# Splitting the weights of a transformer stack inside the program instead of ahead of it

## The chip, the cores and the metric

One NeuronCore of a Trainium2 chip runs the whole program. The metric is the time on the device in microseconds, median over the runs. The engines are TensorE (PE), VectorE (DVE), ScalarE (ACT), GpSimd (POOL), and SyncE (SP), which here only issues DMAs.

## What is computed

Eight sequences of 256 rows by 128 go through four blocks. Blocks 0 and 2 have two attentions of 16 heads of 64 (to themselves, then to a context of width 96) and a gated feed-forward; block 1 has a causal and a cross attention of 16 heads of 8 and a feed-forward; block 3 has one cross attention of 16 heads of 8 and a feed-forward. The core of the reference, shortened:

```python
def _attn(xq, xc, Wq, Wk, Wv, Wo, bo):            # blocks 0 and 2
    q, k, v = xq @ Wq, xc @ Wk, xc @ Wv           # to 16 heads
    attn = softmax(einsum('bnhd,bshd->bhns', q, k) * scale)
    return einsum('bhns,bshd->bnhd', attn, v).reshape(B, N, 1024) @ Wo + bo
x = _attn(_ln(x, g1, b1), _ln(x, g1, b1), Wq1, Wk1, Wv1, Wo1, bo1) + x
x = _attn(_ln(x, g2, b2), context, Wq2, Wk2, Wv2, Wo2, bo2) + x
x = _geglu_ff(_ln(x, g3, b3), Wp, bp, Wf, bf) + x
```

## The kernel before

Everything is held in float32, and projections are made more exact by splitting both operands into two parts: `hi`, the value rounded to the format that TensorE reads (`float32r`), and `lo`, what is left. The helper `three` multiplies hi by lo, lo by hi and hi by hi into one bank. A weight is split by one ScalarE copy (`hi`, L971) and one VectorE operation `raw * scale - hi` (`lo`, L1094).

**Order of the work.** Four sequences (slots s = 0 to 3) are in flight, in two rounds. A round has seven phases p, one for each attention: phases 0, 1, 4, 5 are *big* (heads of 64), 2, 3, 6 are *small* (heads of 8). For every phase and sequence there are eight units, one for each pair of heads; 448 units in all. One loop over steps i runs the same list on all engines, unit i in step i, so that a big step has, for TensorE: the turn of the weights of unit i-2, first head (`turn_p`, L891, into the bank `ps_w`), scores of unit i (L814), the turn for the second head, the projection of unit i+1 (`project`, L639 to L641, also `ps_w`), the output of unit i-3 (L910). For VectorE, in this order: `keep_output` (`ot`, L1245), `keep_pt` for the first head (`pt<-ps_w`, L1241), `row_max` for the first head (`negmax`, L1213), `over_sum` (`rden`, L1237), the pieces of slot 2i, `keep_pt` for the second head, `row_max` for the second head, the pieces of slot 2i+1. For ScalarE: exponentials of the first head (L1019), pieces of slot 2i, `keep_qk` (L1050), exponentials of the second head, pieces of slot 2i+1. For GpSimd: `normalise` of both heads (`pr<-pr,rden`, L1277).

**Pieces** are all the rest: `in` (take a sequence in), `xn`, `h`, `ht` (normalise, turn, split the activations), `v`, `q`, `k`, `gate`, `up`, `ff`, `f`, `y`, `bias`, ... The function `plan` gives each a slot, two slots to a step, greedily by due time; every engine runs its part of a piece in that slot. The semaphores are tallies (`Tally`) that count a whole engine's pieces in that order, so an engine always runs in order.

**Weights.** `qk_ring` holds the parts of Wq and Wk for two big phases, `wv_ring` those of Wv for one; the other weights are resident. The program has a head (L565 to L585, L964 to L971, L1091 to L1096): SP brings 25 whole matrices one after another into `areas` borrowed from `v`, `ot` and `ft`; ScalarE and VectorE split them; the parts for the rings are stored to DRAM (`qk_scratch`, `wv_scratch`) and fetched from there when a ring place comes free (L601, L609, L610). TensorE starts only when all are split:

```python
            pe.wait_ge(raw_used, len(jobs))
```

Of the kernel before, what the change touches and what calls it, by code (L numbers as in the profile page):

```python
# [128 lines left out]
SEP = {"y": 3, "f": 3, "in": 3, "xn": 2, "h": 1, "ht": 2, "gate": 2, "up": 2, "ff": 2, "odt": 2, "oT": 2}  # L129


def plan():
# [19 lines left out]
    def inputs_of(p, s, ht):  # L152

        at = 2 * first[p, s]
        if PHASES[p][2]:
            ht["due"] = at - 4
            for j in range(4):
                put("v", [ht] if PHASES[p][1] else [], lo=at - 11, due=at + (1 if j < 2 else 8), p=p, s=s, j=j, h=ht)
            return
        for kind, j, due in (("k", 0, -4), ("q", 0, -4), ("v", 0, 0), ("k", 1, 2), ("q", 1, 2)):  # L160
            put(kind, [ht], lo=at - (11 if kind == "v" else 16), due=at + due, p=p, s=s, j=j, h=ht)
# [3 lines left out]
    def after_phase(p, s, e, x):  # L165
# [13 lines left out]
        if layer in (0, 2):  # L179
            gates = [put("gate", [ht], layer=layer, s=s, j=j, h=ht) for j in range(2)]  # L180
            ffs = [put("up", [gates[j]], layer=layer, s=s, j=j, h=ht, gate=gates[j]) for j in range(2)]
        else:
            ffs = [put("ff", [ht], layer=layer, s=s, j=j, h=ht) for j in range(2)]
# [27 lines left out]
    taken, holds, hs = {}, set(), set()  # L211
# [8 lines left out]
    for q in reversed(pieces):  # L220
        if q["due"] is None:
            after = [o["due"] - SEP[q["kind"]] for o in pieces if q in o["after"] and o["due"] is not None]
            q["due"] = min(after, default=None)
    t, left = -14, [q for q in pieces if q["slot"] is None]
    while left:
# [3 lines left out]
        for q in ready:  # L229
            if q["kind"] in AUX_KINDS:  # L230
# [7 lines left out]
            left.remove(q)  # L238
        t += 1
    pieces.sort(key=lambda q: (q["slot"], {"ht": 0, "h": 2}.get(q["kind"], 1)))  # L240
    for n, q in enumerate(pieces):
        q["id"] = n
    for q in pieces:
# [44 lines left out]
def dve_parts(q):  # L288
# [12 lines left out]
    if k == "ht":  # L301
        return ["hi", "lo"]
    if k in ("up", "q", "k"):
# [10 lines left out]
def act_parts(q):  # L314
# [4 lines left out]
    if k == "h":  # L319
        return ["h"]  # L320
    if k in ("gate", "ff", "q", "k"):
# [26 lines left out]
def build(nc, a, out):  # L348

    with ExitStack() as ctx:  # L350
# [22 lines left out]
        mask_rows = sb("mask_rows", [1, P], BF16)  # L373
# [5 lines left out]
        m_in = [sb(f"m_in{i}", [1, 2, S], U8) for i in range(2)]  # L379
        mask = [sb(f"mask{s}", [1, 2, S], BF16) for s in range(SLOTS)]  # L380
# [37 lines left out]
        qk_dram = nc.dram_tensor("qk_scratch", [4, P, 2, 2, INNER], F32, kind="Internal").ap()  # L418
        wv_dram = nc.dram_tensor("wv_scratch", [4, P, 2, INNER], F32, kind="Internal").ap()

        CONST_OPS = 6
        SETUP_CONSTS = 4
        RESIDENT = LAYERS + len(SMALLS) + 1
# [5 lines left out]
        raw_in = [sem(f"raw_in{i}") for i in range(10)]  # L429
        raw_used = sem("raw_used")  # L430
        const_done = sem("const_done")
        split_hi = sem("split_hi")
        qk_out = [sem(f"qk_out{i}") for i in range(4)]
# [974 lines left out]
```

## Time and profile before

| | us |
|---|---|
| median of 3 runs | 2284.16 |
| lowest, highest | 2279.06, 2317.3 |
| the profiled execution | 2296.92 |
| its span, first to last instruction | 2295.1 |
| mean granted TensorE clock in it | 0.948 of full |

The rows come from the one profiled execution. A share of busy time is a mean over stretches of different kinds; waits and the timeline say what holds an engine up at one place.

### The profile page before, as it was taken

How to read it: one execution, taken by the hardware profiler on the slowest of the kernel's cores; microseconds unless marked ns; L12 is line 12 of the kernel's file. 1: busy time of each engine (PE TensorE's matmuls, PEld its weight loads, DVE VectorE, ACT ScalarE, POOL GpSimd, SP SyncE). 2: the span in 40 equal slices, each digit the busy share in tenths (PEclk: the TensorE clock that was granted, in tenths of full speed). 3: DMA queues.
4: the chain of work that ended last, by engine and by line, in shares of the span. 5: the costliest groups of instructions: out<-in, count | busy, mean ns of one | idle time of the engine just before them, and what ended most of it. 6: DMA issues, size and time to landing. Idle time of an engine off the chain costs nothing.

```text
span 2295.1 us, 42332 instructions
## 1 busy us (share of the span) xinstructions
PE 2106.7 (92%) x15696; PEld 1529.7 (67%) x15696; DVE 1451.3 (63%) x3359; ACT 1317.4 (57%) x3499; POOL 646.3 (28%) x684
## 2 busy tenths in 40 slices
PE   0899999999988999999989999999999899999997
PEld 0667776676666777766667777766766577777665
DVE  4677676564556776665656776664555476766664
ACT  3555566543466655665666556644445665565565
POOL 0444443100003444430023444330000144443200
PEclk9999999995799999999989999997888999999999
DMA  9201001000000010010000010010000000000000
GB/s 336 94 5 48 19 19 33 10 2 1 1 1 1 1 52 11 20 33 10 7 8 6 15 47 1 19 43 1 1 1 1 1 1 15 11 1 1 1 1 10
DMA packets 14265, 51.03 MB, mean 22 GB/s; under 512 B 1800, under 2 KB 5584, under 8 KB 10896
## 3 DMA queue, kind: packets, MB, share of 16 engines
q1 hardware_dynamic: 14064, 48.33, 6.1%
q8 instruction: 129, 2.11, 0.4%
q14 instruction: 72, 0.59, 0.1%
HBM read 35.74 MB, written 12.58 MB: 21 GB/s over the span
## 4 chain that ended last, share of the span: by engine, by line
PE 75%; DVE 11%; ACT 8%; issue 4%; DMA 2%; SPq 0%; POOL 0%; ACTq 0%; DVEq 0%; POOLq 0%
PE ps_s L814 11%; PE ps_w L891 9%; PE ps_o L910 9%; PE ps_x L712 5%; PE ps_x L639 5%; PE ps_s L872 5%; PE ps_o L930 4%; PE ps_w L834 4%; PE ps_x L641 3%; PE ps_x L640 3%; PE ps_x L755 3%; PE ps_s L853 3%; PE ps_w L639 2%; PE ps_w L640 2%; PE ps_w L641 2%
## 5 line engine op out<-in xcount | busy, mean ns | idle before, releaser
L1277 POOL TENSOR_TENSOR pr<-pr,rden 128x512 f32<-128x512 f32 x512 | 529.5, 1051 | 774.7 <-DVE rden L1237 774.7
L1019 ACT ACTIVATE pr<-ps_s,negmax 128x256 f32<-128x256 f32 x1024 | 476.3, 471 | 457.4 <-DVE negmax L1213 446.7
L1241 DVE COPY pt<-ps_w 128x512 f32<-128x512 f32 x512 | 350.7, 685 | 170.5 <-PE ps_w L891 167.1
L1213 DVE TENSOR_REDUCE negmax<-ps_s 128x2 f32<-128x512 f32 x512 | 350.2, 684 | 122.7 <-PE ps_s L814 122.1
L891 PE MATMUL ps_w<-ident,pr 128*128 128x128 f32 x2048 | 318.4, 278 | 44.5 <-DVE pt L1241 40.4
L814 PE MATMUL ps_s<-qk 64*128 64x256 f32 x2048 | 295.5, 407 | 28.6 <-ACT qk L1050 26.1
L891 PEld LDWEIGHTS ps_w<-ident,pr 128*128 128x128 f32 x2048 | 236.0, 142 | 119.9 <-issue 64.4
L1030 ACT ACTIVATE pr<-ps_s 128x512 f32<-128x512 f32 (+1 forms) x384 | 194.9, 561 | 165.1 <-PE ps_s L872 164.5
L910 PE MATMUL ps_o<-pt,v 128*64 128x256 f32 x2048 | 277.7, 392 | 0.0
L1298 POOL TENSOR_TENSOR rstd<-ve,cols 128x2 f32<-128x2 f32 x80 | 55.8, 698 | 708.3 <-DVE ve L1115 707.9
L814 PEld LDWEIGHTS ps_s<-qk 64*128 64x128 f32 x2048 | 180.8, 188 | 83.8 <-issue 52.2
L1019 ACT ACTIVATION_READ_ACCUMULATOR pr<-ps_s,negmax 128x1 f32 x1024 | 203.9, 199 | 0.0
L1050 ACT ACTIVATE qk<-ps_w 128x512 f32<-128x512 f32 x256 | 153.0, 598 | 62.7 <-PE ps_w L641 62.4
L910 PEld LDWEIGHTS ps_o<-pt,v 128*64 128x64 f32 x2048 | 124.3, 136 | 71.8 <-issue 2.4
L872 PE MATMUL ps_s<-ident_r,negshift 128*128 128x256 f32 (+1 forms) x768 | 153.4, 326 | 13.2 <-DVE negshift L1233 10.6
L999 ACT ACTIVATE side<-ps_x,cols 128x256 fp32r<-128x256 f32 x192 | 97.9, 561 | 113.4 <-PE ps_x L768 61.6
L712 PEld LDWEIGHTS ps_x<-wo_ring,ot 128*128 128x128 f32 x1024 | 123.9, 191 | 41.1 <-issue 34.8
L712 PE MATMUL ps_x<-wo_ring,ot 128*128 128x128 f32 x1024 | 148.0, 287 | 2.4 <-DVE ot L1245 2.4
L872 PEld LDWEIGHTS ps_s<-ident_r,negshift 128*128 128x128 f32 x768 | 113.9, 209 | 37.1 <-DVE negshift L1233 16.9
L1245 DVE COPY ot<-ps_o 128x256 f32<-128x256 f32 x256 | 106.8, 417 | 46.4 <-PE ps_o L910 46.2
L639 PE MATMUL ps_w<-ht,qk_ring 128*128 128x256 f32 x384 | 130.6, 340 | 1.4 <-DVE negshift L1233 1.4
L1229 DVE TENSOR_REDUCE raw_negmax<-ps_w 128x4 f32<-128x1024 f32 x64 | 78.3, 1223 | 78.9 <-PE ps_w L834 78.7
(162 smaller groups left out, 3619.4 us busy)
## 6 DMA issues: line engine op xcount, KB each, us to landing
qk_ring<-qk_scratch SPq DMA_DIRECT2D x9, 1024.0 KB, 5.3
qk_scratch<-qk_ring SPq DMA_DIRECT2D x6, 1024.0 KB, 11.2
wo_ring<-in_wo SPq DMA_DIRECT2D x8, 512.0 KB, 3.4
wv_ring<-wv_scratch SPq DMA_DIRECT2D x4, 768.0 KB, 5.1
wv_ring<-wv_scratch SPq DMA_DIRECT2D x3, 1024.0 KB, 4.8
qk_ring<-qk_scratch SPq DMA_DIRECT2D x3, 768.0 KB, 8.0
v<-in_wq SPq DMA_DIRECT2D x3, 512.0 KB, 8.2
qk_scratch<-qk_ring SPq DMA_DIRECT2D x2, 768.0 KB, 17.1
```

What stands on the lines that cost most here:

```text
L639: pe.matmul(o, w_hi, m_lo, start=start, stop=False)
L712: last = pe.matmul(o, ot[:, g, t * P:(t + 1) * P], w[:, g, :], start=(g == 0 and t == 0), stop=(g == len(groups) - 1 and t == NT - 1))
L814: last = pe.matmul(scores_bank(u, ab)[:, t, :], both[r:r + 64, 0, t * P:(t + 1) * P], both[r:r + 64, 1, :], start=True, stop=True)
L872: last = pe.matmul(o, shift, one, start=False, stop=(t == NT - 1))
L891: last = pe.transpose(ps_t[:, at:at + P], weights(u, ab)[:, t, k * P:(k + 1) * P], ident[:, :])
L910: last = pe.matmul(ps_o[r:r + 64, 0:S], v[s % 2][:, k * INNER + h * DH:k * INNER + (h + 1) * DH], turned(u, ab)[:, k * S:(k + 1) * S], sta ...
L1019: last = act.activation(weights(u, ab)[:, t, :], scores_bank(u, ab)[:, t, :], ACT.Exp, bias=negmax[:, u % SM_N, ab, t:t + 1], accum_out=de ...
L1030: act.activation(wide(weights(u, ab)[:, :, :])[:, 0:n], wide(scores_bank(u, ab)[:, :, :])[:, 0:n], ACT.Exp).then_inc(exp_ready.sem, 1)
L1050: act.activation(qk[n % QK_N][:, :, :], ps_q[:, :, :], ACT.Copy).then_inc(qk_kept.sem, 1)
L1213: dve.tensor_reduce(negmax[:, u % SM_N, ab, :], scores_bank(u, ab)[:, :, :], AX.X, ALU.max, negate=True).then_inc(max_ready.sem, 1)
L1241: dve.tensor_copy(turned(u, ab)[:, :], ps_t).then_inc(pt_ready.sem, 1)
L1277: pool.tensor_tensor(w[:, :, :], w[:, :, :], over_den.unsqueeze(2).to_broadcast([P, NT, S]), ALU.mult).then_inc(pn_ready.sem, 1)
```

## The change

The 25 whole matrices become 63 jobs, most of them halves of 128 by 512: 32 for the rings of Wq and Wk (8 big phases of two rounds, two matrices, two halves), 16 for Wv, 15 for the resident weights, 9 of which are those of the small phases. Each is a piece of kind `split` with a slot of its own from `plan`. Six stand ahead of the first unit (both matrices of phase 0's ring and its Wv). In later slots at most one job is placed within two slots, except for the two halves of a Wv, which get a slot together. In the plan, steps 2 to 20 have one each (slots 4, 6, ..., 40); ring halves stand at steps 34 to 37, 66 to 69, 162 to 165, 194 to 197, 258 to 261 and 290 to 293; pairs of Wv halves at steps 23, 55, 151, 183, 248, 279 and 375. No other piece changes its slot.

A raw half is loaded into one of two new tiles `stage` (the first six also into `ft` and `ot`), two jobs ahead; the high part is one ScalarE operation, the low part one VectorE operation in the same slot, which waits for it. No part goes to DRAM, so in round 2 the ring halves are loaded and split again. SP follows the slots as well. `rows` has a semaphore of its own. The four masks lie in rows 32*s of one tile. TensorE's wait for all splits goes; each matmul waits for the splits that it reads.

```diff
+def weight_jobs():
+
+    ring = [("qk", n, k, half) for n in range(4 * ROUNDS) for k in range(2) for half in range(2)]
+    values = [("wv", n, 0, half) for n in range(4 * ROUNDS) for half in range(2)]
+    resident = [("up", l, 0, half) for l in range(LAYERS) for half in range(2 if l in (0, 2) else 1)]
+    resident += [(kind, p, 0, 0) for p in SMALLS for kind in ("k", "q", "v")]
+    return ring, values, resident
...
+    splits = {}
+    ring, values, resident = weight_jobs()
+    for key in ring:
+        n = key[1]
+        lo = -13 if n == 0 else 4 if n == 1 else 2 * (first[big_phase(n - 2), SLOTS - 1] + PAIRS - 1) + 6
+        splits[key] = put("split", lo=lo, due=2 * first[big_phase(n), 0] - 4, job=key, s=0)
+    for key in resident:
+        splits[key] = put("split", lo=6, job=key, s=0)
+    for key in values:
+        n = key[1]
+        splits[key] = put("split", lo=-13, due=2 * first[big_phase(n), 0] - 7, job=key, s=0)
...
+            if q["kind"] == "split":
+                if q["lo"] > 0 and {t - 1, t} & split_at:
+                    continue
+                split_at.add(t)
...
+        def weight_job(job):
+
+            kind, n, k, half = job
+            cut = slice(512 * half, 512 * half + 512)
+            if kind == "qk":
+                r = D if k == 0 else rows_of(BIGS[n % 4])
+                hi, lo = (qk_ring[n % 2][0:r, k, i, cut] for i in range(2))
+                return hi, lo, a[f"{'wk' if k else 'wq'}{n % 4}"][:, cut], BIG_SCALE if k == 0 else 1.0
+            if kind == "wv":
+                r = rows_of(BIGS[n % 4])
+                return wv_ring[0:r, 0, cut], wv_ring[0:r, 1, cut], a[f"wv{n % 4}"][:, cut], 1.0
+            if kind == "up":
+                return w_up[n][:, 0, cut], w_up[n][:, 1, cut], a[f"w_up{n}"][:, cut], 1.0
+            r = D if kind == "q" else rows_of(n)
+            w = dict(q=wq, k=wk, v=wv)[kind][n]
+            return w[0:r, 0, :], w[0:r, 1, :], a[f"w{kind}{n}s"], SMALL_SCALE if kind == "q" else 1.0
...
+        jobs = [q["job"] for q in ORDER if q["kind"] == "split"]
+        NUMBER = {job: j for j, job in enumerate(jobs)}
+        areas = [stage[0][:, :], stage[1][:, :], wide(ft[:, 0:2, :]), wide(ft[:, 2:4, :]), wide(ot[:, 0:2, :]), wide(ot[:, 2:4, :])]
+        FIRST_JOBS = len(areas)
+
+        def area_of(j):
+            return j if j < FIRST_JOBS else j % 2
+
+        def raw(job):
+
+            j = NUMBER[job]
+            r, n = weight_job(job)[2].shape
+            return areas[area_of(j)][0:r, 0:n]
...
+            def load_raw(j):
+
+                if j >= FIRST_JOBS:
+                    before = j - 2 if j - 2 >= FIRST_JOBS else j % 2
+                    sp.wait_ge(*dve_side.after((SPLIT[jobs[before]]["id"], "low")))
+                sp.dma_start(raw(jobs[j]), weight_job(jobs[j])[2]).then_inc(raw_in[area_of(j)], 16)
...
             load_inputs(0)
+            for j in range(FIRST_JOBS):
+                load_raw(j)
             load_inputs(1)
+            sp.dma_start(rows[:, :, :], a["rows"]).then_inc(rows_in, 16)
...
+            def piece(q):
+                kind, s = q["kind"], q["s"]
+                if kind == "split":
+                    j = NUMBER[q["job"]]
+                    if j < 2:
+                        load_raw(FIRST_JOBS + j)
+                    elif FIRST_JOBS <= j < len(jobs) - 2:
+                        load_raw(j + 2)
+                elif kind == "in":
+                    n = q["p"] // NP * SLOTS + s + 2
+                    if n < B:
+                        load_inputs(n)
...
-            pe.wait_ge(raw_used, len(jobs))
...
-            for j, job in enumerate(jobs):
-                r, n = job["src"].shape
-                act.wait_ge(raw_in[j % NA], 16 * (j // NA + 1))
-                if job["store"] == 1:
-                    act.wait_ge(wv_out[2], 32)
-                if job["first"] in (0, 1):
-                    act.wait_ge(qk_out[job["first"] + 2], 32)
-                act.activation(job["hi"][0:r, :], raw(j), ACT.Copy, scale=job["scale"]).then_inc(split_hi, 1)
...
+                if kind == "split":
+                    job = q["job"]
+                    j, (hi, _, _, scale) = NUMBER[job], weight_job(job)
+                    act.wait_ge(raw_in[area_of(j)], 16 * sum(area_of(o) == area_of(j) for o in range(j + 1)))
+                    if job[0] == "qk" and job[1] >= 2:
+                        last = first_unit(big_phase(job[1] - 2), SLOTS - 1) + PAIRS - 1
+                        act.wait_ge(*qk_ready.after(last))
+                    elif job[0] == "wv" and job[1] >= 1:
+                        act.wait_ge(*aux_ready.after(find("v", p=big_phase(job[1] - 1), s=SLOTS - 1, j=3)["id"]))
+                    act.activation(hi, raw(job), ACT.Copy, scale=scale).then_inc(act_side.sem, 1)
+                    return
...
-            for j, job in enumerate(jobs):
-                r, n = job["src"].shape
-                dve.wait_ge(split_hi, j + 1)
-                dve.scalar_tensor_tensor(out=job["lo"][0:r, :], in0=raw(j), scalar=job["scale"],
-                                         in1=f32(job["hi"][0:r, :]), op0=ALU.mult,
-                                         op1=ALU.subtract).then_inc(raw_used, 1)
...
+                elif kind == "split":
+                    hi, lo, _, scale = weight_job(q["job"])
+                    dve.wait_ge(*act_side.after((q["id"], "high")))
+                    tick(dve.scalar_tensor_tensor(out=lo, in0=raw(q["job"]), scalar=scale, in1=f32(hi),
+                                                  op0=ALU.mult, op1=ALU.subtract))
```

VectorE in step 5, where names with numbers are tiles (`pt` the turned weights, `ps_s` the scores, `qk_ring1` the ring's second place, `stage1` the raw half). Before, then changed:

```order
L1241 COPY pt2<-ps_w 128x512
L1213 TENSOR_REDUCE negmax<-ps_s1 128x2
L1237 RECIPROCAL rden<-den 128x4
L1241 COPY pt3<-ps_w 128x512
L1213 TENSOR_REDUCE negmax<-ps_s2 128x2
L1245 COPY ot<-ps_o 128x256
```

```order
L1246 COPY pt2<-ps_w 128x512
L1218 TENSOR_REDUCE negmax<-ps_s1 128x2
L1242 RECIPROCAL rden<-den 128x4
L1135 SCALAR_TENSOR_TENSOR qk_ring1<-stage1,qk_ring1 96x512
L1246 COPY pt3<-ps_w 128x512
L1218 TENSOR_REDUCE negmax<-ps_s2 128x2
L1250 COPY ot<-ps_o 128x256
```

The low part stands between `rden` and the copy for the second head.

ScalarE at the same place, from `qk` of step 4 on (`pr,den<-ps_s` are the exponentials of one head, two operations; x4 are those of the second head of one step and the first of the next). Before, then changed:

```order
L1050 ACTIVATE qk<-ps_w 128x512
L1019 ACTIVATE pr,den<-ps_s,negmax 128x256 x4
L1050 ACTIVATE qk<-ps_w 128x512
L1019 ACTIVATE pr,den<-ps_s,negmax 128x256 x2
L987 ACTIVATE side<-ps_x,cols 128x256
```

```order
L1058 ACTIVATE qk<-ps_w 128x512
L1027 ACTIVATE pr,den<-ps_s,negmax 128x256 x4
L985 ACTIVATE qk_ring<-stage 96x512
L1058 ACTIVATE qk<-ps_w 128x512
L1027 ACTIVATE pr,den<-ps_s,negmax 128x256 x2
L995 ACTIVATE side<-ps_x,cols 128x256
```

The high part stands behind the exponentials of the step's first head and ahead of `qk` and of those of the second.

VectorE at the start, the last splits of the head before (`wq`, `wk`, `wv` of phase 6) and the six halves of the changed kernel. Before, then changed:

```order
L1094 SCALAR_TENSOR_TENSOR wk<-v,wk 96x512
L1094 SCALAR_TENSOR_TENSOR wv<-v,wv 96x128
L1137 COPY x<-x_in 128x256
L1139 TENSOR_TENSOR ct<-c_in,ct 96x256
L1140 TENSOR_SCALAR mask<-m_in 1x512
```

```order
L1115 TENSOR_SCALAR ve<-mv 128x2
L1135 SCALAR_TENSOR_TENSOR qk_ring<-stage,qk_ring 128x512 x2
L1135 SCALAR_TENSOR_TENSOR qk_ring<-ft,qk_ring 128x512 x2
L1135 SCALAR_TENSOR_TENSOR wv_ring<-ot,wv_ring 128x512 x2
L1128 TENSOR_SCALAR xn<-x,mv,rstd 128x128 x2
```

The first sequence is now taken in ahead of the splits, and six halves instead of 25 matrices stand in front of the first `xn`.

## Rows read from the trace of the kernel before

**Rows 1.** The page: busy time of each engine; the chain that ended last.

```profile
PE 2106.7 (92%) x15696; PEld 1529.7 (67%) x15696; DVE 1451.3 (63%) x3359; ACT 1317.4 (57%) x3499; POOL 646.3 (28%) x684
...
PE 75%; DVE 11%; ACT 8%; issue 4%; DMA 2%; SPq 0%; POOL 0%; ACTq 0%; DVEq 0%; POOLq 0%
```

**Rows 2.** Waits of TensorE: who waited for whom, us in total, times, longest.

```profile
PE ps_x L741 <- DVE xn L1128: 58.8, 2, 55.8
PE ps_w L891 <- DVE pt L1241: 40.4, 58, 2.8
```

**Rows 3.** Timeline of the head: start, duration, engine, operation, [idle before <- releaser].

```profile
9.56 1.06 ACT L971 ACTIVATE qk_ring<-v 128x1024 fp32r<-128x1024 f32 x1 [7.54 <-DMA v<-in_wq]
...
11.06 1.06 ACT L971 ACTIVATE qk_ring<-v 128x1024 fp32r<-128x1024 f32 x1 [0.44 <-DMA v<-in_wk]
...
55.10 0.60 DVE L1128 TENSOR_SCALAR xn<-x,mv,rstd 128x128 f32<-128x128 f32 x2 [0.89 <-POOL rstd L1298]
```

**Rows 4.** Splits of 512 columns: ScalarE (timeline), VectorE (groups by form, mean ns).

```profile
41.75 0.61 ACT L971 ACTIVATE w_up<-ft 128x512 fp32r<-128x512 f32 x1
...
L1094 DVE SCALAR_TENSOR_TENSOR wq<-v,wq 128x512 fp32r<-128x512 f32 x2 | 1.4, 686 | 0.2 <-ACT wq L971 0.2
```

**Rows 5.** Timeline of step 13, a short big step, to the next scores.

```profile
130.78 1.14 PE L814 MATMUL ps_s<-qk 64*128 64x256 f32 x8
...
131.96 0.69 DVE L1213 TENSOR_REDUCE negmax<-ps_s 128x2 f32<-128x512 f32 x1 [0.38 <-PE ps_s L814]
...
132.66 0.66 DVE L1241 COPY pt<-ps_w 128x512 f32<-128x512 f32 x1
...
132.82 2.04 POOL L1277 TENSOR_TENSOR pr<-pr,rden 128x512 f32<-128x512 f32 x2 [3.50 <-DVE rden L1237]
...
133.60 0.60 ACT L1050 ACTIVATE qk<-ps_w 128x512 f32<-128x512 f32 x1
...
134.43 0.60 PE L891 MATMUL ps_w<-ident,pr 128*128 128x128 f32 x4
...
134.96 1.13 PE L814 MATMUL ps_s<-qk 64*128 64x256 f32 x8
```

**Rows 6.** Timeline of step 3, which has an `in` piece.

```profile
75.88 1.14 PE L814 MATMUL ps_s<-qk 64*128 64x256 f32 x8
...
77.76 0.26 DVE L1137 COPY x<-x_in 128x256 f32<-128x256 f32 x1
...
79.62 0.42 DVE L1139 TENSOR_TENSOR ct<-c_in,ct 96x256 fp32r<-96x256 f32 x1 [1.60 <-ACT ct L978]
...
82.36 0.63 PE L891 MATMUL ps_w<-ident,pr 128*128 128x128 f32 x4 [1.39 <-DVE pt L1241]
```

**Rows 7.** VectorE's `ht` with two SBUF inputs: all 88 (min/median/max ns), one beside GpSimd.

```profile
L1171 DVE TENSOR_TENSOR ht<-side,ht x88: 424/426/1187, 58.0 to 2284.4; 128x256 fp32r<-128x256 f32 x88
...
136.99 2.22 POOL L1277 TENSOR_TENSOR pr<-pr,rden 128x512 f32<-128x512 f32 x2 [0.77 <-DVE rden L1237]
...
137.12 1.19 DVE L1171 TENSOR_TENSOR ht<-side,ht 128x256 fp32r<-128x256 f32 x1
```

**Rows 8.** Timeline: scores that begin steps 2, 21, 34 and 38.

```profile
72.17 1.13 PE L814 MATMUL ps_s<-qk 64*128 64x256 f32 x8
...
170.66 1.14 PE L814 MATMUL ps_s<-qk 64*128 64x256 f32 x8
...
232.60 1.13 PE L814 MATMUL ps_s<-qk 64*128 64x256 f32 x8
...
253.53 1.13 PE L814 MATMUL ps_s<-qk 64*128 64x256 f32 x8
```

**Rows 9.** End of step 11 and start of 12 (timeline); busy by engine with granted clock.

```profile
123.28 1.09 PE L891 MATMUL ps_w<-ident,pr 128*128 128x128 f32 x4 [2.12 <-DVE pt L1241]
...
124.30 2.08 PE L814 MATMUL ps_s<-qk 64*128 64x256 f32 x8
...
123.00:127.00 4.00, 3.72 (x15) 2.51 (x16) 2.33 (x5) 1.51 (x5) 1.31 (x2) 0.57 0.01 2
```

More of the change, by code:

```diff
@@ L209, in part_of @@
         return q["kind"] == "y" and PHASES[q["p"]][2]
-    taken, holds, hs = {}, set(), set()
+    taken, holds, hs, split_at = {}, set(), set(), set()
     for q in pieces:
@@ L221, in plan @@
         if q["due"] is None:
-            after = [o["due"] - SEP[q["kind"]] for o in pieces if q in o["after"] and o["due"] is not None]
+            after = [o["due"] - SEP[q["kind"]] for o in pieces if o["due"] is not None and any(x is q for x in o["after"])]
             q["due"] = min(after, default=None)
@@ L237, in plan @@
             q["slot"] = q["start"] = t
-            left.remove(q)
+            left = [o for o in left if o is not q]
         t += 1
@@ L242, in plan @@
         q["id"] = n
+        if q["kind"] == "split":
+            SPLIT[q["job"]] = q
     for q in pieces:
@@ L302, in dve_parts @@
         return ["hi", "lo"]
+    if k == "split":
+        return ["low"]
     if k in ("up", "q", "k"):
@@ L320, in act_parts @@
         return ["h"]
+    if k == "split":
+        return ["high"]
     if k in ("gate", "ff", "q", "k"):
@@ L513, in build @@
-        for l in range(LAYERS):
-            jobs.append(dict(src=a[f"w_up{l}"], scale=1.0, store=None, ring=None, first=None,
-                             hi=w_up[l][:, 0, :], lo=w_up[l][:, 1, :]))
-        for p in SMALLS:
-            for nm, w, sc in (("wq", wq, SMALL_SCALE), ("wk", wk, 1.0), ("wv", wv, 1.0)):
-                jobs.append(dict(src=a[f"{nm}{p}s"], scale=sc, store=None, ring=None, first=None,
-                                 hi=w[p][:, 0, :], lo=w[p][:, 1, :]))
-        stores = [j for j, job in enumerate(jobs) if job["ring"] is not None or job["store"] is not None]
@@ L522, in build @@
-        late_stores = [j for j in stores if jobs[j]["ring"] in (0, 1) or jobs[j]["store"] == 0]
-        stores = [j for j in stores if j not in late_stores]
-        def raw(u):
-            r, n = jobs[u]["src"].shape
-            return areas[u % NA][0:r, 0:n]
+        def weight_job(job):
[13 more added lines that the diff above has]
+            return w[0:r, 0, :], w[0:r, 1, :], a[f"w{kind}{n}s"], SMALL_SCALE if kind == "q" else 1.0
@@ L624, in _ @@
+            for slot in range(2 * FIRST_STEP, 2 * LAST_STEP + 2):
+                for q in SLOT.get(slot, []):
+                    piece(q)
             for i in range(2):
@@ L692, in await_inputs @@
                         by_dve.append(source_made(q))
+                        wide_v = kind == "v" and PHASES[q["p"]][2]
+                        job = ("wv", big_number(q["p"]), 0, q["j"] // 2) if wide_v else (kind, q["p"] % NP, 0, 0)
+                        by_dve.append((SPLIT[job]["id"], "low"))
                 if by_dve:
@@ L790, in project @@
                             (find("in", p=p // NP * NP, s=s)["id"], "clo")]
+                    made += [(SPLIT["qk", i, m, half]["id"], "low") for m in range(2) for half in range(2)]
                     pe.wait_ge(*dve_side.after(dve_side.last(made)))
-                    if s == 0:
-                        pe.wait_ge(qk_in[i % 2], 32 * (i // 2) + 16)
                 if small(u - 1):
```

148 lines of the change are left out of this document (44 added, 104 removed).

## Prediction

> **What bounds the kernel now.** I read the page first: the span, the busy shares and the chain that ended last. TensorE carries 75% of the chain, VectorE 11%, ScalarE 8% [rows 1]. Then the waits of TensorE, longest first: the largest is one wait of 55.8 us for the first normalised tile, the head of the program, in which TensorE does nothing; behind it come only short ones, 40.4 us in 58 pieces for VectorE's copy of the turned weights [rows 2]. So there are two things to see: a head of 55.8 us that an edit can cut directly, and a body in which TensorE is the bound but VectorE follows so closely that its delays already come through. The timeline of the head says what it is made of: the first raw matrix is touched by ScalarE at 9.56, the normalised tile `xn` is written from 55.10, and all between is the splitting of weights [rows 3]; TensorE starts at 55.8 [rows 2]. Last I read one short step of a big phase row by row (step 13), because that is where the removed work goes.
>
> **The head.** 25 splits of whole matrices become 6 splits of halves. One half costs ScalarE 0.61 and VectorE 0.69 us [rows 4]. The halves are asked for right behind the first input, and the whole matrix asked for a little later than that was in use at 9.56 [rows 3]; I take 8.3 us for the moment at which VectorE can begin low parts. Then 6 x 0.69 = 4.1, then 0.7 from the start of `xn` to TensorE [rows 2, 3], which gives 13.2 us, and with the gap in front of `xn` 13.3. Saved: 55.8 - 13.3 = **42.5 us**, with bounds of 40 (nothing usable before 9.56 + 0.61) and 44 (data at 7). TensorE waits for nothing there that hides this, so all of it reaches the end. The stores to DRAM and the reloads go too; no wait of TensorE names one, so I cost them at nothing.
>
> **A split inside a big step.** This is the price. The high part stands on ScalarE between the first exponentials and `keep_qk`; the low part on VectorE between the first row maximum and the second copy `keep_pt`. VectorE runs in order, so it now stands still from the end of the row maximum until ScalarE has finished the exponentials of the same half and the high part. From step 13, counted from the start of its scores at 130.78 [rows 5]: row maximum at 1.18, ScalarE free of the first exponentials (start of `keep_qk`) at 2.82; high part until 3.43; low part 3.46 to 4.15; the copy `pt` (0.66 in the row, 0.69 taken) until 4.84; 0.1 for the signal and 0.53 from the first turn of the weights to the next scores (134.43 to 134.96) make **5.5 us**. The second copy gates the next step because the next turn writes the bank that this copy empties. The step now lasts 4.2 us (130.78 to 134.96).
>
> The nearest thing the trace has to such a handover is the piece `in` in step 3: VectorE copies at 77.76 and then stands 1.60 us for ScalarE's `ct` until 79.62; TensorE's next turn then waits 1.39 us for the copy `pt`, and from the scores at 75.88 to the next ones, 0.5 behind that turn at 82.36, the step lasts 7.0 us [rows 6]. So the stall is real and reaches TensorE.
>
> There is a second part. GpSimd divides both halves right behind `rden`, from 132.82 to 134.86 [rows 5], or 2.04 to 4.08 of the step. The low part reads two operands from SBUF. The one operation of VectorE that does this in these steps, `ht<-side,ht`, takes 0.42 us alone and 1.19 when it starts 0.13 us after GpSimd's pair [rows 7]: it waited some 0.76 us, until the first of the two was over. The low part would start at 3.46, in the second of the pair, and wait to about 4.0. That makes 4.7 for its end and **6.0 us** for the step. The Trainium skill, "SBUF — State Buffer", section "SBUF: two separate sides", speaks against this change: a VectorE operation with two SBUF inputs and a GpSimd operation exclude each other for a whole instruction. By that rule a step with a split takes 6.0 us, without it 5.5; rows 7 agree.
>
> VectorE is then busy nearly throughout such a step (the copy `ot` 0.4, two copies `pt`, two row maxima and the low part at 0.69 each, and some 2.1 of waiting: 6.0), so what else it has to do adds up: `xn` 0.6 for one pair, `ht` 0.7, the sum and statistics of `y` 1.5.
>
> **The sum over the steps.** The planner gives each step from 2 to 20 one split.
> - Steps 2 to 20 last 98.5 us now (72.17 to 170.66) [rows 8]. After: 19 steps of 6.0 = 114.0; step 3 with its `in` goes from 7.0 to 7.7, since part of the new stall lies under the one for `ct`: 1.7 more; step 11 has an `in` and a `y`: 1.7 + 1.5; further VectorE work of `xn` (0.6, 1.1, 0.6), `ht` 0.7 and `y` 1.5: 4.5; the three 128-column tiles `wv` save 0.4 each: -1.2. In all 122.2, **+23.7 us**.
> - Three groups of four splits in big phases (steps 34 to 37, 162 to 165, 258 to 261): 20.9 us now (232.60 to 253.53) [rows 8]; after 4 x 6.0, and 1.5 for a `y` and 0.6 for an `xn`: 26.1; +5.2 each, **+15.6**.
> - Two splits in one even slot (steps 23, 151, 248, 375): 6.0 + 0.69 = 6.7 us, in short steps like step 13 with its 4.2; 2.5 each, **+10**.
> - Two in an odd slot (steps 55, 183, 279), behind the second exponentials and with GpSimd mostly idle: I take 0.8 each, **+2.4**; bounds 0 and 2.5.
> - 12 splits in small phases, where VectorE has no second copy behind the split that TensorE needs at once: no row shows their cost; bounds 0 and the low part's 0.69 each, I take 0.3: **+3.6**.
> - The clock: in step 11 TensorE waited 2.12 us, and right behind it the granted clock was 0.57 for 4 us [rows 9], that is partly the lower of the two levels (1.2 and 2.4 GHz); the wait of 1.39 us in step 3 [rows 6] did not lower it. Steps with a split leave gaps of 1.5 to 1.9 us, between the two. I take a few such drops, in steps that have idle time to absorb them: **+5**, bounds 0 and 44 (below).
>
> Together 60.3 - 42.5 = +18 us. The profiled execution took 2296.9 us (span 2295.1), so 2315; it stands 0.56% above the median of the runs shown, 2284.2. Carried over by that ratio: **2302 us**, or +0.8%. The head has been cut by 42 us and the body has given it back.
>
> **Rivals.**
> - *The splits are mostly hidden.* VectorE is idle for 37% of the span and ScalarE for 43% [rows 1], and a split could slide into that. Then they cost perhaps 10 us in all: 2284 - 42 + 10 = 2252. For it: TensorE's waits for VectorE's copy are only 40 us today [rows 2], so there is slack in the 5.6 us steps. Against it: the chain through the handover is longer than a short step, whatever the idle share [rows 1]. Chance 0.17.
> - *Slower by over 2%: the clock falls through the whole of the stretches with splits.* TensorE's work in a short step is some 4.1 us; in a 6.0 us step that leaves it idle for a third. At the lower clock the scores took 2.08 us in step 12 [rows 9] instead of 1.13 [rows 8], and they lie in the chain of VectorE; with the turn behind them 1.3 us more a step, over the 19 + 12 + 3 steps with long gaps 44 us: 2284 + 13 + 44 = 2341. It decides if the gap of 1.5 to 1.9 us is enough to lower the clock, each time. Against it: after the wait of 2.12 us the clock was back within 4 us, and step 3 didn't lose it. The Trainium skill, "TensorE: Matmul & The Clock Gate", section "HAM oscillation", has idle gaps between bursts of matmuls lower the clock again and again; that rule would make this the case, and step 11 agrees while step 3 doesn't. Chance 0.12.
> - *The change does only part of what it says at the head.* Behind the six halves 2.7 MB (by their shapes) of rows and weights are asked for on the same queue, and jobs 6 and 7 behind those. If they came late, step 2 would wait. Against it: in the head now the second whole matrix was in use 1.5 us after the first [rows 3], and step 2 is some 17 us behind TensorE's start. If TensorE starts at 25 instead of 13 us, the time is 2314. Chance 0.06.
>
> **How the numbers follow.** The forecast has 0.65, with 2285 to 2320 as its own range: 13 us less if GpSimd doesn't get in the way, more if the odd slots and the clock cost double; the three runs before lie between 2279 and 2317 besides. The range for 8 in 10 reaches half way into the first two rivals: 2258 to 2332. A measurement of this kernel tells about 2% from no change, that is 2238 and 2330. Slower beyond it: the second rival and the forecast's tail, 0.13. Faster beyond it: even with free splits 42.5 us are 1.9%, so 0.03. The rest, 0.84, is no change.
>
> **What would show it.** TensorE's first wait should be 13 to 15 us. The row of VectorE's low part should read clearly above 686 ns in big phases (near 1.2 us) and 0.69 in small ones. VectorE should show a new wait, low part on ScalarE's high part, of some 1.6 us each, 40 us or more in all. TensorE's waits for the copy `pt` should rise from 40 to about 90 us. Steps 2 to 20 should last 120 us from first scores to last. I am wrong if those steps stay near 100 us, or if the granted clock of that stretch is well under 0.9.

## The result and the profile after

| | before | after | ratio after / before, 95% interval |
|---|---|---|---|
| median, range, runs (us) | 2285.46, 2269.59 to 2317.3, 20 | 2304.4, 2285.55 to 2327.52, 20 | 1.0086 [1.0059, 1.0113] |

The changed kernel is 0.9% slower: no change by the 2% of the forecast, resolved all the same by 20 runs of each. 2302 us had been predicted. Some executions of every kernel are slower at a lower clock, the profiled one of the changed kernel among them (2324.66 us, span 2322.9, clock 0.934 against a mean of 0.945), so the ratios here and below leave them out and are not the quotients of the medians, and whole spans are not compared, but stretches with their clock.

The page of the changed kernel, busy time and chain [rows 1]:

```profile
PE 2141.7 (92%) x15696; PEld 1545.6 (67%) x15696; DVE 1477.4 (64%) x3397; ACT 1330.6 (57%) x3537; POOL 648.7 (28%) x684
...
PE 72%; DVE 15%; ACT 8%; issue 4%; DMA 0%; SPq 0%; POOL 0%; ACTq 0%; DVEq 0%
```

VectorE has gained 4 points of the chain, though it is busy for only 1 point more of the span. Its share of busy time would not have told that. Waits of TensorE, and the new ones of VectorE (us in total, times, longest) [rows 2]:

```profile
PE ps_w L898 <- DVE pt L1246: 79.8, 91, 3.3
...
PE ps_x L750 <- DVE xn L1128: 16.8, 2, 13.9
...
DVE qk_ring L1135 <- ACT qk_ring L985: 25.9, 19, 1.5
DVE wv_ring L1135 <- ACT wv_ring L985: 15.7, 8, 3.9
DVE w_up L1135 <- ACT w_up L985: 6.1, 4, 1.5
DVE wq L1135 <- ACT wq L985: 4.6, 3, 1.5
DVE wk L1135 <- ACT wk L985: 4.6, 3, 1.5
DVE wv L1135 <- ACT wv L985: 3.6, 3, 1.2
```

The wait for the first `xn` has fallen from 55.8 to 13.9 us. In exchange VectorE now stands for ScalarE's high parts, 60.5 us in 40 waits, and TensorE's waits for the copy `pt` have doubled from 40.4 to 79.8. The head of the changed kernel (timeline) [rows 3]:

```profile
7.12 0.63 ACT L985 ACTIVATE qk_ring<-stage 128x512 fp32r<-128x512 f32 x1 [0.83 <-DMA stage<-in_wq]
...
8.22 0.69 DVE L1135 SCALAR_TENSOR_TENSOR qk_ring<-stage,qk_ring 128x512 fp32r<-128x512 f32 x1 [0.15 <-DVE ve L1115]
...
11.84 1.39 DVE L1135 SCALAR_TENSOR_TENSOR wv_ring<-ot,wv_ring 128x512 fp32r<-128x512 f32 x2 [0.23 <-ACT wv_ring L985]
...
13.15 0.59 DVE L1128 TENSOR_SCALAR xn<-x,mv,rstd 128x128 f32<-128x128 f32 x2
...
13.89 0.66 PE L750 MATMUL ps_x<-ident,xn 128*128 128x128 f32 x2 [13.89 <-DVE xn L1128]
```

Low parts begin at 8.22, six of 0.69 us follow with gaps of 0.2 to 0.4 us, and TensorE starts at 13.9. The price is in the steps with a split. Step 37, the last of a group of four (timeline, not all rows) [rows 5]:

```profile
237.01 1.13 PE L821 MATMUL ps_s<-qk 64*128 64x256 f32 x8
...
238.27 0.67 DVE L1218 TENSOR_REDUCE negmax<-ps_s 128x2 f32<-128x512 f32 x1
...
239.10 2.04 POOL L1282 TENSOR_TENSOR pr<-pr,rden 128x512 f32<-128x512 f32 x2 [3.95 <-DVE rden L1242]
...
239.89 0.63 ACT L985 ACTIVATE qk_ring<-stage 128x512 fp32r<-128x512 f32 x1
...
240.54 1.14 DVE L1135 SCALAR_TENSOR_TENSOR qk_ring<-stage,qk_ring 128x512 fp32r<-128x512 f32 x1 [1.52 <-ACT qk_ring L985]
...
241.61 0.68 DVE L1246 COPY pt<-ps_w 128x512 f32<-128x512 f32 x1
...
242.44 0.63 PE L898 MATMUL ps_w<-ident,pr 128*128 128x128 f32 x4 [1.24 <-DVE pt L1246]
...
242.99 0.92 PE L821 MATMUL ps_s<-qk 64*128 64x256 f32 x6
```

The row maximum ends at 238.94 and `rden` at 239.03; then VectorE stands for 1.52 us until the high part (239.89 to 240.52) is there, and the low part then lasts 1.14 us, beside the second division of GpSimd (the pair runs from 239.10 to 241.14). The copy that TensorE waits for comes behind both. The step lasts 5.98 us; before it lasted 4.18.

The three largest groups of low parts, 50 of the 63 (min/median/max ns, first and last start) [rows 4]:

```profile
L1135 DVE SCALAR_TENSOR_TENSOR qk_ring<-stage,qk_ring x30: 678/692/1148, 8.2 to 1547.8; 128x512 fp32r<-128x512 f32 x22, 96x512 fp32r<-96x512 f32 x8
L1135 DVE SCALAR_TENSOR_TENSOR wv_ring<-stage,wv_ring x14: 675/688/1149, 164.7 to 1952.0; 96x512 fp32r<-96x512 f32 x8, 128x512 fp32r<-128x512 f32 x6
L1135 DVE SCALAR_TENSOR_TENSOR w_up<-stage,w_up x6: 1141/1142/1324, 59.7 to 149.5; 128x512 fp32r<-128x512 f32 x6
```

Most rows of this form last 0.69 us, or 1.14 beside GpSimd; two of w_up last 1.32 (steps 6 and 14). Not every step has all parts of the price. In step 35 the low part has the whole wait and no lengthening, and the step goes from 5.64 to 6.80 us (timeline):

```profile
227.75 0.69 DVE L1135 SCALAR_TENSOR_TENSOR qk_ring<-stage,qk_ring 128x512 fp32r<-128x512 f32 x1 [1.52 <-ACT qk_ring L985]
```

In steps 6 and 14 it is the other way round. `ht` stands ahead of the low part, so the wait is only 0.12 us, the row lasts 1.32, and the steps grow by 1.44 all the same. Where the time went, by the first scores of the steps:

| stretch | before | after | change | forecast |
|---|---|---|---|---|
| first scores | 64.9 | 23.2 | -41.7 | -42.5 |
| steps 2 to 20 | 98.5 | 121.5 | +23.0 | +23.7 |
| three groups of four, each | 20.93 | 24.64 | +3.7 | +5.2 |
| pairs of splits in even slots (23, 151, 248, 375) | 3.95 to 4.90 | 6.52 to 6.99 | +9.8 together | +10 |
| pairs in odd slots (55 to 57, 183 to 185, 279 to 281) | 57.8 | 63.8 | +6.0 together | +2.4 |
| groups in small phases | 58.4 | 57.0 | +1.5, -3.0, 0.0 | +3.6 |

The -3.0 is a drop of the clock in the trace before that the other trace doesn't have, and the +1.5 is one in step 66 of the changed kernel (0.75 there); the low parts of the small phases wait for nothing and last 0.68 us. With the -3.0 the stretches sum to +7, and to some +10 without. Part of that is clock too: steps 2 to 20 have more of the lower level than before, and so do steps 24 and 152, right behind a pair (+1.0 and +1.6, outside the table). The rest of the difference is the clock elsewhere, below.

### The profile page after: what moved, and what is told of

Same layout as the page of the kernel before. It is cut to its first block, busy times and chain, and to the rows that moved or that the text cites. A ratio compares the mean times of both kernels' runs of the same rounds, so it can differ in the third digit from the quotient of the medians.

```text
span 2322.9 us, 42371 instructions
## 1 busy us (share of the span) xinstructions
PE 2141.7 (92%) x15696; PEld 1545.6 (67%) x15696; DVE 1477.4 (64%) x3397; ACT 1330.6 (57%) x3537; POOL 648.7 (28%) x684
## 3 DMA queue, kind: packets, MB, share of 16 engines
HBM read 23.42 MB, written 1.05 MB: 11 GB/s over the span
## 4 chain that ended last, share of the span: by engine, by line
PE 72%; DVE 15%; ACT 8%; issue 4%; DMA 0%; SPq 0%; POOL 0%; ACTq 0%; DVEq 0%
PE ps_s L821 11%; PE ps_w L898 9%; PE ps_o L917 8%; PE ps_x L643 5%; PE ps_s L879 5%; PE ps_x L721 5%; PE ps_o L937 5%; PE ps_w L841 4%; PE ps_x L645 3%; PE ps_x L644 3%; DVE negmax L1218 3%; PE ps_s L860 3%; PE ps_x L764 3%; DVE pt L1246 3%; ACT pr L1027 2%
## 5 line engine op out<-in xcount | busy, mean ns | idle before, releaser
L898 PE MATMUL ps_w<-ident,pr 128*128 128x128 f32 x2048 | 320.0, 279 | 84.3 <-DVE pt L1246 79.8
L879 PEld LDWEIGHTS ps_s<-ident_r,negshift 128*128 128x128 f32 x768 | 115.7, 212 | 36.9 <-DVE negshift L1238 15.6
```

Source lines behind the costliest of these rows:

```text
L879: last = pe.matmul(o, shift, one, start=False, stop=(t == NT - 1))
L898: last = pe.transpose(ps_t[:, at:at + P], weights(u, ab)[:, t, k * P:(k + 1) * P], ident[:, :])
```

## The experiments

Each stretch in them is taken from first scores to first scores, as in the table.

**The low part one step later.** It becomes a piece of its own, two slots behind the high part, at the same place in a step:

```diff
+    for q in [q for q in pieces if q["kind"] == "split"]:
+        later = 2 if q["slot"] > 0 else 0
+        put("low", slot=q["slot"] + later, job=q["job"], s=0)
...
-                elif kind == "split":
-                    dve.wait_ge(*act_side.after((q["id"], "high")))
+                elif kind == "low":
+                    dve.wait_ge(*act_side.after((SPLIT[q["job"]]["id"], "high")))
```

> The low part moves one step later, to the same place of the step (behind rden, in front of the second copy pt); the high part stays. VectorE no longer waits for ScalarE. My theory (handover 1.5 us plus GpSimd block 0.5 us): the wait of the low part on the high part disappears, the low part itself still meets GpSimd, now the first of its pair, so its row reads 1.1 to 1.4 us; a short step with a split lasts 4.8 us instead of 6.0; steps 2 to 20 about 108 us instead of 121.5; time about 2265. Rival (GpSimd's block is the price, the handover is idle time anyway): short step stays at 5.7 or more, time 2295 or more.

2282.73 us (2239.25 to 2312.94, 6 runs), 0.9883 [0.9781, 0.9985] against the kernel before. Steps 13 and 37 are back at 4.17 and 4.18 us, where I had expected 4.8: the low part now starts ahead of GpSimd's pair and lasts 0.66 us. The steps of the groups of four in big phases cost nothing themselves. But the last low part of each group now stands in the step behind, after an `ht`, where it meets GpSimd, lasts 1.52 us and costs: that step, 262, grows by 1.44 at full clock with no wait for ScalarE at all, and in the first two groups a drop of the clock follows (3.0 us together in each). In small phases two groups cost nothing and one 1.0. Steps 2 to 20 keep +8.1, and the pairs in odd slots rise to +3.7 to +5.1 each, with a drop of the clock in each; I have not traced them further. The median misses the expected 2265; at equal clock (below) it is 2273.

**One slot later.** The same edit with `later = 1`, which puts the low part behind the second row maximum of the same step, after the copy that TensorE waits for.

> The low part moves one slot later: behind the second row maximum of the same step, where ScalarE has long finished the high part and GpSimd is mostly idle. My theory: neither wait is left, a short step with a split lasts 4.2 to 4.4 us, steps 2 to 20 about 101 us, the low part's row reads 0.69; time about 2255, which is faster than the kernel before by over 1%. Rival (the added work of VectorE, 0.7 us, delays TensorE wherever it stands): short step at least 4.9, steps 2 to 20 at least 111 us, time 2275 or more.

2258.13 us (2229.9 to 2296.09, 6 runs), 0.9798 [0.9729, 0.9867]. The same kernel once more, on another occasion:

> The kernel with the low part one slot later, once more, on another occasion. Its six runs gave 2258 us and 0.980 [0.973, 0.987] against the kernel before; the version with the value halves apart and two slots in the small phases gave 2262 and 0.986 [0.982, 0.990]. If the first number is a property of the kernel: 2250 to 2262 us, ratio below 0.985. If it was luck of six runs and the two versions are worth the same: 2260 to 2266, ratio 0.985 to 0.989. In the trace the stretches of the steps should read as the first time: steps 2 to 20 at 103, step 13 at 4.17, groups of four 20.9 in phases of 1024 columns and +2.4 in the small ones.

2241.83 us (2225.15 to 2254.56, 6 runs), 0.9821 [0.9767, 0.9875]. The median lies below the expected 2250 to 2262, the ratio holds. Step 37 of the first of these runs:

```profile
213.44 1.13 PE L829 MATMUL ps_s<-qk 64*128 64x256 f32 x8
...
215.31 0.66 DVE L1254 COPY pt<-ps_w 128x512 f32<-128x512 f32 x1
...
215.89 0.68 DVE L1226 TENSOR_REDUCE negmax<-ps_s 128x2 f32<-128x512 f32 x1
...
216.26 0.63 ACT L993 ACTIVATE qk_ring<-stage 128x512 fp32r<-128x512 f32 x1
...
216.92 1.14 DVE L1143 SCALAR_TENSOR_TENSOR qk_ring<-stage,qk_ring 128x512 fp32r<-128x512 f32 x1 [0.35 <-ACT qk_ring L993]
...
217.62 0.92 PE L829 MATMUL ps_s<-qk 64*128 64x256 f32 x6
```

Here the low part still waits 0.35 us and still lasts 1.14 us beside GpSimd, and the step lasts 4.18 us all the same: nothing that TensorE needs at once stands behind it. That the row would read 0.69 was wrong, and it did not matter. Steps 2 to 20 cost +4.5 (the second time +3.6), three of the four pairs in even slots +0.6, groups in small phases +2.4, +1.3 and +2.4, with drops of the clock in them (in the second run the third group costs 0.9 without one).

**No handover.** After the first six, the low part is computed from the raw half and a tile of constants, so that it doesn't wait for ScalarE:

```diff
-                    dve.wait_ge(*act_side.after((q["id"], "high")))
-                    tick(dve.scalar_tensor_tensor(out=lo, in0=raw(q["job"]), scalar=scale, in1=f32(hi),
+                        tick(dve.scalar_tensor_tensor(out=lo, in0=raw(q["job"]), scalar=scale,
+                                                      in1=wide(rows[0:r, 0:n // D, :]), op0=ALU.mult, op1=ALU.subtract))
```

> The changed kernel, but in all splits after the first six the low part is computed from the raw half and the tile rows instead of the high part, at the same place and with two SBUF inputs; it waits for the raw half alone. The low parts are not those of the reference. Undoes the handover and leaves GpSimd's block. My theory: like the variant one step later, short step 4.8 us, steps 2 to 20 about 108, low part 1.1 to 1.4 us, time about 2265. Rival (GpSimd's block is the price): no gain over the changed kernel, 2295 or more.

2270.72 us (2249.01 to 2302.11, 12 runs), 0.9936 [0.9895, 0.9976]. Step 37:

```profile
215.46 0.66 DVE L1144 SCALAR_TENSOR_TENSOR qk_ring<-stage,rows 128x512 fp32r<-128x512 f32 x1
...
215.62 2.39 POOL L1291 TENSOR_TENSOR pr<-pr,rden 128x512 f32<-128x512 f32 x2 [3.07 <-DVE rden L1251]
216.04 0.69 DVE L1255 COPY pt<-ps_w 128x512 f32<-128x512 f32 x1
```

The low part starts ahead of GpSimd's pair and lasts 0.66 us; the pair takes 2.39 instead of 2.04, so now GpSimd seems to be the one that waits. The edit has thus taken away the wait and the lengthening together, in this step. The copy starts 2.45 us into the step (216.04 - 213.59), against 1.87 in the kernel above (215.31 - 213.44), and the step lasts 4.18 us in both: there are at least 0.58 us of slack. Steps 2 to 20 cost +4.6, and nearly all of it in steps 6, 7 and 14. In step 14 (and 6) `ht` stands ahead, and the low part meets the second half of GpSimd's pair:

```profile
98.46 2.22 POOL L1291 TENSOR_TENSOR pr<-pr,rden 128x512 f32<-128x512 f32 x2 [0.77 <-DVE rden L1251]
...
99.71 1.52 DVE L1144 SCALAR_TENSOR_TENSOR w_up<-stage,rows 128x512 fp32r<-128x512 f32 x1
```

VectorE does not stand idle in front of it, it lasts 1.52 us, and the step grows by 1.45, as much as in the changed kernel. The pairs in even slots keep +1.3, +1.3, +0.4 and +1.3 as well: their second low part lasts 1.52. So the low part is free in a short step, but not where it is lengthened and a step has no slack.

**Handover kept, one input taken away.** After the first six the low part is the raw half times the scale, behind the same wait:

```diff
-                    tick(dve.scalar_tensor_tensor(out=lo, in0=raw(q["job"]), scalar=scale, in1=f32(hi),
-                                                  op0=ALU.mult, op1=ALU.subtract))
+                        tick(dve.tensor_scalar(out=lo, in0=raw(q["job"]), scalar1=scale, scalar2=None,
+                                               op0=ALU.mult))
```

> Left out: of every split after the first six, the low part's values; in its place VectorE writes the raw half times the scale, 512 columns, at the same place in its step and still behind the wait for ScalarE's high part, but with one input instead of two. The handover is kept and the block of GpSimd is taken away as far as it comes from the two inputs. In the run without the handover it was the other way round: short step with a split 4.18 us as in the kernel before (changed kernel 6.0 to 6.1), steps 2 to 20 at +4.6. If the wait is the price (1.5 us and what TensorE then loses) and work and block only add their own length: the row lasts 0.3 to 0.7 instead of 1.14 us and the short step stands at 5.2 to 5.6, steps 2 to 20 at +14 to +18, groups of four +1.5 to +3 each, pairs in even slots +1 to +2; median 2282 to 2296 us. If block and work need the handover in order to cost anything and are then the larger part (rival): short step under 4.7, steps 2 to 20 under +9, median under 2280. If the wait costs the same whatever stands behind it: short step 5.8 or more, steps 2 to 20 above +20.

2297.23 us (2272.85 to 2324.49, 12 runs), 1.0069 [1.0028, 1.0111]. Step 37 and all forms of w_up and ring:

```profile
229.10 1.14 PE L821 MATMUL ps_s<-qk 64*128 64x256 f32 x8
...
232.64 0.88 DVE L1139 TENSOR_SCALAR qk_ring<-stage 128x512 fp32r<-128x512 f32 x1 [1.52 <-ACT qk_ring L985]
...
234.26 0.63 PE L898 MATMUL ps_w<-ident,pr 128*128 128x128 f32 x4 [0.96 <-DVE pt L1250]
...
234.82 0.92 PE L821 MATMUL ps_s<-qk 64*128 64x256 f32 x6
```

```profile
L1139 DVE TENSOR_SCALAR qk_ring<-stage x28: 413/427/882, 34.6 to 1568.3; 128x512 fp32r<-128x512 f32 x20, 96x512 fp32r<-96x512 f32 x8
...
L1139 DVE TENSOR_SCALAR w_up<-stage x6: 876/878/1060, 59.9 to 144.7; 128x512 fp32r<-128x512 f32 x6
```

The wait is the same 1.52 us, the row is 0.88 instead of 1.14, and the step 5.72 instead of 5.98: the step pays for the row one to one. I had expected 5.2 to 5.6 for the step and at most 2296 for the median. Steps 2 to 20 stay at +17.3, the groups of four at +2.7 (8.0 in all). One input did not take the block away: the row is 0.43 alone and 0.88 beside GpSimd, the same 0.45 us more as with two inputs (0.69 and 1.14). So this run separates the length of the row from the wait, but not the block from the wait; that is done by step 35, where no row is lengthened: 0.69 costs +1.16, 0.43 costs +0.90, and 0.66 without the wait (no handover) costs nothing.

**Fewer splits.** 38 of the 63 splits are left out (later phases compute with the weights of an earlier one):

```diff
+    ring, values = [key for key in ring if key[1] < 2], [key for key in values if key[1] < 1]
```

> The changed kernel without the splits of the rings after the first fill (38 of 63: 12 single ones in big steps, 12 in small ones, 7 pairs); later phases use stale weights. It measures that part of the body's price. By my sizes (5.2 per group of four in big phases, 2.5 per pair in an even slot, 0.3 per small one, odd pairs 0.8) 33 us; by the trace of the changed kernel 3.7 x 3, 2.6 x 4, 2 x 3, 1.5 in all: 29 us, so about 2275; steps 2 to 20 stay at 121.5. Rival (the second half of the price is the granted clock, lowered by these stretches): over 40 us, 2264 or less.

2269.15 us (2247.86 to 2278.62, 12 runs), 0.9943 [0.99, 0.9987]: 35 us under the changed kernel by the medians, a little over the 29 to 33 expected and under the 40 of the rival; 25 of them are left at equal clock (below). Steps 2 to 20 keep +21.8, and from step 22 on every step of the big phases stands as in the kernel before, within 0.15 us wherever both have the full clock. So the work's part of the price lies in the steps that hold a split and the one behind them.

**Splits in even slots, one each.** The low part one slot later in big phases, two in small ones, and:

```diff
-                if q["lo"] > 0 and {t - 1, t} & split_at:
+                if t > 0 and ({t - 1, t} & split_at or t % 2):
                     continue
```

> The low part is a piece of its own: one slot after the high part in the phases of 1024 columns, two slots after it in the small phases; and no split stands in an odd slot or in one slot with another (the seven pairs of value halves become two splits in neighbouring steps). From the traces of the two runs that moved the low part: steps 2 to 20 as with one slot, +4.5; groups of four +0 in all three places (one slot costs 2.4 in the small ones, two cost nothing); pairs in even slots, +0.6 each together, about 0 when separated; pairs in odd slots, +0.8 to +1.1 each together behind the table load, about 0 in even slots. With the head's -41.7 that is -37 us on a profiled run at equal clock, against -33 with one slot everywhere and -15 for the changed kernel without its lower clock: median 2246 to 2258 us, ratio to the kernel before 0.976 to 0.987, and 0 to 8 us under the run with one slot everywhere, no more than the measurement can tell. Rival: with every wait gone TensorE is granted a lower clock still, since it never idles, and the median stays at 2258 or above with a mean clock under 0.946. Second rival: the value halves, half a step later, make the later pieces wait (projections of v right behind them); then the steps from 56, 184 and 280 on show it, +1 us or more.

2262.5 us (2236.46 to 2280.28, 12 runs), 0.9856 [0.9816, 0.9897]. Two of the three groups in small phases cost nothing (the second 1.0) and the pairs in even slots +0.1, as expected. The odd pairs stay at +2.7, +1.0 and +2.6, and the second split of each, now a step further on, costs +0.6 more; in two of three cases the clock is lower (busy time by engine, granted clock):

```profile
305.30:328.40 23.10, 19.62 (x136) 14.69 (x134) 11.79 (x23) 18.07 (x45) 6.64 (x7) 0.93 0.04 12
1442.40:1465.40 23.00, 20.80 (x136) 15.69 (x134) 11.77 (x23) 18.09 (x45) 6.62 (x7) 0.85 0.04 13
```

The median misses the expected 2246 to 2258. It is not told apart from the kernel with one slot everywhere, so these further edits are worth nothing that can be measured.

## Why it came out as predicted

**The head** was right: -42.5 forecast, -41.7 measured, TensorE's first wait 13.9 us where 13.3 stood in the sum.

**The handover.** The forecast had the short step at 5.5 us by the wait and 6.0 with the block. Measured: 5.98 and 6.10 (steps 37 and 13). Taking the wait away (no handover, one step later) or moving what waits behind TensorE's copy (one slot later) brings the step to 4.18. The three rows can be put together: wait and low part are 1.52 + 1.14 = 2.66 us and the step grew by 1.80; with the shorter row 1.52 + 0.88 = 2.40 and 1.54. The slack is 0.86 us both times. The low part alone, 0.66 or 0.69, is less than that and costs nothing, as the run without the handover shows. By this sum, without the block but with the wait, the step would last 5.53 us, the forecast's first number; no run has shown that for a short step, but step 35 (+1.16 with the wait of 1.52 and a row of 0.69) shows that the wait costs without the block. In a short step the low part itself would have been free, the handover is what cost. That is most of the price and not all: of +23.0 in steps 2 to 20 the version without the handover keeps +4.6, and of +9.8 for the pairs in even slots +4.4. There the lengthened row is the price.

**The block by GpSimd** was there, 0.69 to 1.14 us, of the forecast's size (0.5). The Trainium skill, "SBUF — State Buffer", section "SBUF: two separate sides", has VectorE's fast two-port modes hold the same exclusive pair of ports as operations with two SBUF inputs; the run with one input agrees, its row of 0.43 us grew to 0.88. In step 37 GpSimd's pair ends at 241.14 and the low part at 241.68; in the version with one input 233.24 and 233.52: the row lasts until the pair is over and 0.54 or 0.28 us more. That it costs only where TensorE's copy stands behind it is shown by the kernel with the low part one slot later (same 1.14, no cost in the step), and that it can cost without any handover by steps 6 and 14, which the forecast did not single out.

**Steps 2 to 20**: +23.7 forecast, +23.0 measured, but the agreement is partly luck. Some 4 of the 23.0 are clock (an estimate: 0.94 against 0.98 by the slope below), which the forecast had in a term of its own. And the 128-column tiles of `wv`, which were to save 0.4 each, are shorter in one case of three: their rows last 1.07 us in steps 10 and 13, until GpSimd's pair is over, and 0.29 in step 19. **The pairs in even slots**: 10 and 9.8. **The groups of four** were mis-sized: 5.2 each forecast, 3.7 measured, 15.6 and 11.1 in all. I had added VectorE's `xn` and `y` on top of four steps of 6.0; four such steps alone would be 24.0, and 24.64 was measured (5.92, 6.80, 5.93, 5.99). The 0.6 of `xn` and about half of the 1.5 of `y` went into gaps.

**The pairs in odd slots** were mis-sized too, 0.8 each where +2.6, +0.9 and +2.6 came (three steps each), on the edge of my bounds. At step 55 ScalarE loads a table of functions ahead of the exponentials (timeline of the changed kernel):

```profile
338.66 1.28 ACT L1027 ACT_TABLE_LOAD   x1
...
340.87 1.14 ACT L985 ACTIVATE wv_ring<-stage 128x512 fp32r<-128x512 f32 x2
...
341.53 1.29 DVE L1135 SCALAR_TENSOR_TENSOR wv_ring<-stage,wv_ring 128x512 fp32r<-128x512 f32 x2 [3.90 <-ACT wv_ring L985]
...
343.90 0.63 PE L898 MATMUL ps_w<-ident,pr 128*128 128x128 f32 x4 [2.89 <-DVE pt L1246]
```

VectorE stands 3.90 us for the high parts and TensorE 2.89 us for the copy. I had looked only at GpSimd there, and not at what ScalarE does ahead of the split. The three versions that move or free the low part all keep +1.04 in steps 56 and 280, and the one with a single split there +0.52: that is close to the lengths of two high parts on ScalarE (1.14 us) and of one (0.62), which no placement on VectorE took away. The rest of the +2.6 is VectorE's wait, with a drop of the clock to 0.90 in those two stretches. Moving these splits to even slots did not bring the time back in the one trace, so that the load is the cause stays argued.

**The small phases**: 3.6 forecast; 0.0 measured in the group that no drop of the clock covers, and the versions that leave the splits where they are and have no drop in the first group (no handover, one input) have 0.0 there too. This term should have been nothing. **DMA**: 12.3 MB less are read and 11.5 MB less written (35.74 to 23.42, 12.58 to 1.05 MB), and no stretch shows a gain from it, as costed.

**The clock** was mis-sized. Busy time and clock of steps 2 to 20, the kernel before and then the changed one:

```profile
72.20:170.70 98.50, 93.39 (x671) 67.40 (x670) 69.97 (x159) 56.92 (x192) 44.26 (x46) 0.98 0.01 1
```

```profile
30.50:152.00 121.50, 99.49 (x671) 70.28 (x670) 86.28 (x176) 64.58 (x207) 44.80 (x46) 0.94 0.12 36
```

Same 671 matmuls, clock 0.98 and 0.94: the stretches at the lower level were short, and the rival in which the clock falls through the whole stretch did not happen. But over whole runs the mean granted clock was 0.9528 before (58 runs) and 0.9452 after (20 runs). Within each kernel, time follows that mean: over 144 runs of eight kernels in nine series, each taken about its own mean, the slope is 17.5 us for 0.01, and what is left is 1.9 us. 0.0076 are 13 us, where I had 5. Carried to a clock of 0.950 by this slope the kernels stand at:

| kernel | mean us | mean clock | at 0.950 |
|---|---|---|---|
| before | 2288.3 | 0.9528 | 2293 |
| changed | 2304.9 | 0.9452 | 2297 |
| handover, one input | 2295.7 | 0.9449 | 2287 |
| low part one step later | 2280.0 | 0.9460 | 2273 |
| 38 splits left out | 2265.9 | 0.9534 | 2272 |
| no handover | 2271.1 | 0.9451 | 2263 |
| even slots, one each | 2259.8 | 0.9507 | 2261 |
| one slot later, first and second time | 2259.4, 2242.4 | 0.9510, 0.9603 | 2261, 2261 |

So the means, 16.6 us apart, are 3 us of work and 13 us of clock. (The 20 runs of the kernel before that stand in the first table have a mean of 2290.1 and no clock on record; by the slope that makes 3 and 12.) The forecast's +18 had 13 of work and 5 of clock: the sum was right partly because two errors of size offset each other. That is luck, and the mechanism of the single step is not. Why the changed kernel is granted less is open. It is not the handover's waits alone, since the kernel without them has 0.9451 too. It is not steps 2 to 20 alone either: with the 38 later splits left out the mean is 0.9534, as before, though those steps keep +21.8. What the table does show is a sorting: the four kernels whose later low parts stand ahead of a copy `pt` have 0.9449 to 0.9460, the others 0.9507 to 0.9603. That this place is the cause has not been tested. The section "HAM oscillation" of the Trainium skill ("TensorE: Matmul & The Clock Gate"), which the prediction named beside the slower rival, describes waits for a DMA that are longer than the gaps here, so it did not make this the case; the prediction applied it too widely. Steps 2 to 20, with a wait of about 1.2 us in a short step, kept 0.94.

**The rivals.** "The splits are mostly hidden" gave 2252 and was wrong for this placement, for the reason given against it. Moving one operation by one slot makes it true: 2261 at equal clock, 32 us or 1.4% under the kernel before.

## What to carry over

When work is split over two engines that each run in order, write out where the second half waits and what stands behind it: the wait and its own length, less the slack of the step, is the price (here 1.52 + 1.14 - 0.86 = 1.80 us in a short step, 42 us saved at the head and all of it given back). The idle shares of the engines don't tell that. Look also for what lengthens the second half: in a step without slack a row of 1.52 instead of 0.66 cost 1.45 us with no wait at all. Put the dependent half behind the last thing that the bounding engine needs in that step; there neither its wait nor its length cost the short step anything. And compare long kernels at equal granted clock, or with the clock beside the time, before a difference under 1% is put down to an edit.

## What was not expected of the hardware

- Time follows the mean granted clock closely: 17.5 us for 0.01 on 2290 us, with 1.9 us left over. The same kernel gave medians of 2258 and 2242 us on two occasions, at mean clocks of 0.951 and 0.960, and both are 2261 at 0.950.
- GpSimd's division lengthened VectorE's row by the same 0.45 us whether it read one tile (0.43 to 0.88) or two (0.69 to 1.14), when both started 1.44 us behind the pair's start. What counts is the pair's end: a row of 0.66 that started 1.25 us behind lasted 1.52, and one of 128 columns, 0.26 alone, lasted 1.07. When VectorE's operation came first, GpSimd's pair took 2.39 us instead of 2.04.
